# First outer products, the turn of q and the norm's small steps moved between engines in a four-layer block

**Trace summary.** The page is one execution under the profiler, slowest core; times in us unless marked ns, Lnnn a source line. Parts: engine busy times, 40 slices in busy tenths (PEclk is TensorE's granted clock), DMA queues, the critical chain, the costliest instruction groups (busy, mean ns, idle before and its releaser), DMA issues.

```text
span 336.7 us, 7032 instructions
## 1 busy us (share of the span) xinstructions
PE 328.7 (98%) x2626; PEld 320.4 (95%) x2626; DVE 218.2 (65%) x436; ACT 179.0 (53%) x284; POOL 206.8 (61%) x220
## 2 busy tenths in 40 slices
PE   6999899999999999999999999999999999999996
PEld 5888799999999999999999999999999999999996
DVE  4999999573644576967597673878398743522353
ACT  2359887352474368623866449563965226522232
POOL 4999689265883558737485757988694435333310
PEclk9999999999999999999999999999999999999999
DMA  5999999757542113220356741222120303042100
GB/s 148 331 412 389 234 216 212 153 133 238 154 136 65 33 29 106 61 66 0 98 156 189 228 134 40 62 64 53 28 78 20 96 16 95 31 81 54 41 33 31
DMA packets 27553, 39.95 MB, mean 119 GB/s; under 512 B 4288, under 2 KB 23424, under 8 KB 27520
## 3 DMA queue, kind: packets, MB, share of 16 engines
q1 hardware_dynamic: 26336, 32.93, 31.9%
q0 software_dynamic: 1152, 6.55, 9.6%
q10 hardware_dynamic: 32, 0.02, 0.0%
HBM read 38.12 MB, written 1.37 MB: 117 GB/s over the span
## 4 chain that ended last, share of the span: by engine, by line
PE 83%; DVE 10%; issue 4%; DMA 1%; DVEq 0%; ACT 0%; SPq 0%; ACTq 0%
PE U L981 48%; PE DN L1014 27%; DVE oc L1143 4%; PE M L846 3%; DVE prod L1136 2%; PE M L934 2%; DMA xs<-in_x 1%; DVE bstq L1094 1%; PE DN L889 1%; PE DN L890 1%; PE U L887 1%; PE U L890 1%; PE U L889 1%; PE DN L887 1%; DVE bst L1166 0%
## 5 line engine op out<-in xcount | busy, mean ns | idle before, releaser
L981 PE MATMUL U<-xT_hi,w_hi 128*128 128x256 f32 x488 | 127.2, 283 | 0.0
L981 PE MATMUL U<-xT_hi,w_lo 128*128 128x256 f32 x488 | 125.2, 280 | 0.0
L577 POOL TENSOR_TENSOR hT_lo<-av,hT_hi 128x512 fp32r<-128x512 f32 x55 | 75.7, 1376 | 55.8 <-ACT hT_hi L791 55.7
L981 PE MATMUL U<-xT_lo,w_hi 128*128 128x256 f32 x488 | 96.7, 280 | 0.0
L981 PEld LDWEIGHTS U<-xT_hi,w_hi 128*128 128x128 f32 x488 | 92.0, 189 | 0.6
L981 PEld LDWEIGHTS U<-xT_hi,w_lo 128*128 128x128 f32 x488 | 92.1, 189 | 0.2
L981 PEld LDWEIGHTS U<-xT_lo,w_hi 128*128 128x128 f32 x488 | 74.3, 188 | 0.0
L791 ACT ACTIVATE hT_hi<-av 128x512 fp32r<-128x512 f32 x60 | 37.9, 632 | 60.1 <-PE DN L1014 59.9
L1251 DVE TENSOR_TENSOR sil<-G,U 128x512 f32<-128x512 f32 x44 | 30.1, 684 | 56.0 <-PE U L981 48.9
L1014 PE MATMUL DN<-w_hi,hT_hi 128*128 128x256 f32 (+1 forms) x248 | 63.8, 290 | 0.1
L1014 PE MATMUL DN<-w_lo,hT_hi 128*128 128x256 f32 (+1 forms) x248 | 61.5, 281 | 0.0
(11 more groups left out here) (147 smaller groups left out, 481.0 us busy)
## 6 DMA issues: line engine op xcount, KB each, us to landing
G<-gate_rows SPq DMA_DIRECT2D x136, 64.0 KB, 2.1
w_raw<-in_w SPq DMA_DIRECT2D x8, 800.0 KB, 15.1
w_lo<-in_w POOLq DMA_DIRECT2D x8, 800.0 KB, 9.9
w_raw<-in_w SPq DMA_DIRECT2D x10, 512.0 KB, 4.3
G<-gate_rows SPq DMA_DIRECT2D x16, 128.0 KB, 3.1
tz<-taps_with_d SPq DMA_DIRECT2D x1, 1024.0 KB, 9.8
ct<-in_ctx_t SPq DMA_DIRECT2D x4, 256.0 KB, 4.9
out_x<-xs SPq DMA_DIRECT2D x8, 128.0 KB, 1.8
```

The lines of the kernel that those rows point to most:

```text
L577: pool.tensor_tensor(hT_lo[:, q % 2], av[:, q % AVR], hT_hi[:, q % 2].bitcast(F32), ALU.subtract).then_inc(hT_lo_ok, 1)
L981: mm = pe.matmul(dst, w[:, col + t * step:col + t * step + P], xp[:, n % 2, t, :], start=(i == 0), stop=(i == len(parts) - 1))
```

**Timings so far.**

| | before |
|---|---|
| median of 3 executions | 338.75 us (338.46 to 338.81) |
| the profiled execution, own time | 338.44 us |
| its span in the trace | 336.7 us |
| TensorE matmul busy | 328.7 us (98%) |
| VectorE busy | 218.2 us (65%) |
| ScalarE busy | 179.0 us (53%) |
| GpSimd busy | 206.8 us (61%) |
| TensorE's waits of over 0.1 us, longest | 2.4 (start), 0.9 (8.36 us), 0.7 (41.42 us), 0.5 (about 162 us) |
| first product by q on VectorE | starts at 11.03 us |

**Task.**

```python
x = x + tanh(g_xattn[0]) * conv_attn(ctx, ctx, _layernorm(x), ssm_kernel, D, 8)      # layer 0
x = x + tanh(g_ffn[0])   * moe64(_layernorm(x), ...)                                # top 6 of 64
x = x + tanh(g_xattn[1]) * wkv(8, 128, 256, time_decay, time_first, _layernorm(x), ctx)
x = x + tanh(g_ffn[1])   * moe8(_layernorm(x), ...)                                 # top 2 of 8

def conv_attn(k, v, q, ssm_kernel, D, head_dim):      # k = v = ctx, q = layernorm(x)
    kv = einsum("bhil,bhjl->bijhl", k_, v_)            # outer products, 8x8 for each head and step
    y = irfft(rfft(kv) * rfft(ssm_kernel))[..., :L]    # causal convolution along l (256 steps)
    out = y + kv * D
    return einsum("bijhl,bhil->bjhl", out, q_)

def _layernorm(x): return (x - mean(x)) / sqrt(var(x) + 1e-5)
```

**Patch.** The first taps, the four heads' rows of context and the D column are loaded ahead of x. The two outer products of v = 0 go from VectorE to GpSimd, ahead of the statistics' 1/std; VectorE makes those of v = 1, behind the patch and the first statistics. The turns of q stand ahead of units 3 and 13 where they stood ahead of 1 and 10. TensorE's 30 transposes at the start are 10. Adding epsilon and negating the mean go from VectorE to GpSimd in all three kinds of layer norm. In two steps the transpose of y stands ahead of a `down` that it stood behind.

```diff
-Z_DVE = ((0, 0), (0, 1))
+Z_DVE = ((1, 0), (1, 1))
-Q_TURN = (1, 10)
-WARM = 30
+Q_TURN = (3, 13)
+WARM = 10
...
             sp.dma_start(padded[:], conv_pad).then_inc(pad_in, 16)
-            x_piece(0)
-            x_piece(1)
             sp.dma_start(small[:, S_D:SMALL], small_d[:, S_D:SMALL]).then_inc(d_in, 16)
             windows(0, 2, toep_in[0], 0, P)
             sp.dma_start(cr0[:, :, 0:CTX_FIRST], ctx_rev[:, 0, :, 0:CTX_FIRST]).then_inc(ctx_in[0], 16)
+            x_piece(0)
+            x_piece(1)
...
             def rstd_q(p):
                 at = slice(TB * p, TB * (p + 1))
-                pool.wait_ge(qvar_ok, 2 * (min(p, len(Q_PIECES) - 1) + 1))
+                pool.wait_ge(qstep, 2 * Q_PIECES[min(p, len(Q_PIECES) - 1)][1])
+                pool.tensor_scalar(veq[:, at], mvq[:, at, 1], LN_EPS, None, ALU.add).then_inc(qvar_ok, 1)
+                pool.tensor_scalar(negmq[:, at], mvq[:, at, 0], -1.0, None, ALU.mult).then_inc(qvar_ok, 1)
+                pool.wait_ge(qvar_ok, 2 * (p + 1))
...
             def rstd(n):
+                pool.wait_ge(ln_step, 4 * (n + 1))
+                pool.tensor_scalar(ve[:], mv[:, :, 1], LN_EPS, None, ALU.add).then_inc(var_ok, 1)
+                if n > 0:
+                    pool.wait_ge(xn_ok, TB * n)
+                pool.tensor_scalar(negm[:], mv[:, :, 0], -1.0, None, ALU.mult).then_inc(var_ok, 1)
...
+            z_of(0)
             rstd_q(0)
             rstd_q(1)
-            for v in range(1, 6):
+            for v in range(2, 6):
                 z_of(v)
...
+                if q < QN and 0 <= p < 2 and g == QS[m + 1] - QS[m] - 1:
+                    yT(p)
                 if q == TURNED_AT + 1:
                     down(TURNED_AT - LAG)
                 if q >= LAG and q != TURNED_AT:
                     down(q - LAG)
                 if (m, g) in Y_BEHIND:
                     yT(Y_BEHIND[m, g])
-                if q < QN and 0 <= p < 2 and g == QS[m + 1] - QS[m] - 1:
-                    yT(p)
...
+            dve.wait_ge(const_ok, 5)
+            patch(0)
             stats_q(0)
             stats_q(1)
-            dve.wait_ge(const_ok, 5)
-            patch(0)
             dve.wait_ge(ctx_in[0], 16)
             for t in range(NT):
-                outer(dve, 0, t, z_dve)
+                outer(dve, 1, t, z_dve)
...
                 dve.wait_ge(ln_step, 4 * n + 2)
+                if n > 0:
+                    dve.wait_ge(rstd_ok, n)
                 dve.sem_inc(passed_dve, 1)
                 for i in range(TB):
                     dve.bn_aggr(mv[:, i, :], bst[:, i, :]).then_inc(ln_step, 1)
-                dve.wait_ge(ln_step, 4 * n + 4)
-                dve.sem_inc(passed_dve, 1)
-                if n > 0:
-                    dve.wait_ge(xn_ok, TB * n)
-                dve.tensor_scalar(ve[:], mv[:, :, 1], LN_EPS, None, ALU.add).then_inc(var_ok, 1)
-                dve.tensor_scalar(negm[:], mv[:, :, 0], -1.0, None, ALU.mult).then_inc(var_ok, 1)
```

More of the change, by code:

```diff
@@ L551, in rstd2 @@
             def rstd2(p):
+                pool.wait_ge(ln2_step, 4 * (p + 1))
+                pool.tensor_scalar(ve2[:], mv2[:, :, 1], LN_EPS, None, ALU.add).then_inc(var2_ok, 1)
+                if p > 0:
+                    pool.wait_ge(xn2_ok, TB * p)
+                pool.tensor_scalar(negm2[:], mv2[:, :, 0], -1.0, None, ALU.mult).then_inc(var2_ok, 1)
                 pool.wait_ge(var2_ok, 2 * (p + 1))
@@ L1098, in stats_q @@
                     dve.bn_aggr(mvq[:, b, :], bstq[:, b, :]).then_inc(qstep, 1)
-                dve.wait_ge(qstep, 2 * end)
-                dve.sem_inc(passed_dve, 1)
-                dve.tensor_scalar(veq[:, first:end], mvq[:, first:end, 1], LN_EPS, None, ALU.add).then_inc(qvar_ok, 1)
-                dve.tensor_scalar(negmq[:, first:end], mvq[:, first:end, 0], -1.0, None, ALU.mult).then_inc(qvar_ok, 1)
             def patch(hp):
@@ L1287, in stats2 @@
                 dve.wait_ge(ln2_step, 4 * p + 2)
+                if p > 0:
+                    dve.wait_ge(rstd2_ok, p)
                 dve.sem_inc(passed_dve, 1)
@@ L1290, in stats2 @@
                     dve.bn_aggr(mv2[:, i, :], bst2[:, i, :]).then_inc(ln2_step, 1)
[L1291 to L1296, removed]
             def scan(dst, src):
```

**After the run.** Slower: a run takes 2.0% more time than it did.

| | before | after |
|---|---|---|
| median of 6 executions of each | 338.71 us | 345.39 us |
| lowest to highest | 338.21 to 339.19 | 344.17 to 347.17 |
| ratio (95% interval) | | 1.0201 (1.0180 to 1.0223) |
| profiled execution, own time | 338.44 us | 345.68 us |
| its span | 336.7 us | 344.0 us |

The account below looks back on a forecast made before the run. TensorE was taken to bound the kernel, busy for 328.7 of 336.7 us. The sum was 338.75 + 2.75 (later second turn of q) - 0.3 (small steps) = 341.2 us, range 339.6 to 342.6.

Parts of the forecast that it names:

- the later turn of q: Second turn of q, unit 10 to 13: delays the first norm and TensorE's convolution behind it, 2.75 us later.
- I take this as even: At the front, VectorE loses four small operations but gets its first q later; no net gain or loss.
- the taps of the fifth unit: Front: the fifth unit waits for taps landing at 14.50 us, so starting convolutions some 2 us earlier gains little.
- the norm's delay: First layer norm output slips by 3.46 us, from 38.88 to about 42.3, behind ScalarE's ten weight passes.
- the old wait of 0.75 us for VectorE: TensorE's wait at the convolution behind the norm's turn disappears; that convolution starts at 44.2 instead of 41.42 us.
- The early start of the first convolution: Front: the first two convolutions can start some 2 us earlier; the gain was called small.
- Epsilon and sign on GpSimd and the earlier transpose of y: Later norms: VectorE is freed, and y's earlier turn costs nothing if y is ready; 0.3 us taken off.
- The strongest way to the other side: ScalarE is early enough and saved VectorE time removes the 0.75 us wait: 337.9 us; faster was given 0.10.

**Why the prediction was wrong.**

The direction was right, and so was the way in which the later turn of q delays TensorE. The size was not: 2.5 us slower were forecast, 6.7 were measured, outside the range of 339.6 to 342.6 us. Three terms were missing from the sum.

**The main cause** is the second transpose of q, moved from the tenth to the thirteenth convolution unit. ScalarE copies it in program order ahead of ten passes of 1.5 us over the expert weights and the first norm behind them, and TensorE can only wait for that norm: 3.6 us. With this move undone alone the changed kernel took 341.57 us for 345.39. With this move alone the kernel before took 342.48 us for 338.89. With the move kept, but ScalarE's first two passes made in its idle time ahead of the copies, it took 341.08 us. These three runs show it from three sides. The move alone was forecast at 2.75 us and cost 3.6.

**The step that failed, first: "I take this as even", of the front.** The prediction held that the new first 14 us would neither gain nor lose: the taps of the fifth unit land at 14.5 us in any case, and a later first q was evened out by four operations fewer on VectorE. Neither held. TensorE reached the fifth unit at 15.79 us without waiting for taps. VectorE's first product by q came at 14.92 us for 11.03, and VectorE then set the pace of the banks, so that TensorE reached the second turn at 28.19 us, not the 25.8 us that three units (3.46 us) alone would give. That is 2.35 us of the norm's delay of 5.8 us. The delay was forecast as 3.46 us, so the norm was put at 42.3 us and came at 44.7. I had noted that q would come later, and gave it no number.

The reason that I gave for the late q, the two outer products on GpSimd ahead of the first 1/std, is the smallest part of it. The rows of x are loaded behind the taps and the context, and VectorE's statistics end 2.4 us later (7.63 for 5.24), so that GpSimd's outer products, done at 7.92 us, hold up the 1/std by 0.4 us at most. The small steps on GpSimd and a slower power add to it: from the statistics to the first scaled rows of q it takes 2.51 us for 1.55; with these small steps alone in the kernel before, the first product came 0.84 us later and TensorE's turn of the norm 1.8 us later. The last part, up to 0.9 us, is TensorE, whose first matmuls ran at half pace: where they were over sooner, with the same loads and the same GpSimd, the first product came at 14.04 us. The load order and the shorter warm-up were not run alone, so their shares are read from the traces and not shown by a run.

**Second: the clock behind the wait.** The sum took the wait at its length and nothing for what follows. TensorE's granted clock fell to 0.61 and 0.53 in the 4 us behind it, and a convolution and the logits took 1.79 and 1.80 us for 1.10 and 1.00. With 30 unused transposes in the wait the kernel took 343.27 us for 345.39, though the wait for the norm ended only 0.24 us earlier; 1.1 us of the gain is seen in this stretch. The kernel before with the second turn alone moved shows the same slow matmuls (1.91 and 1.71 us).

**Third: gate rows that land late.** GpSimd waited 3.0 us for them at 92.9 us, 1.1 us before the change, and TensorE 1.45 us behind it. Nothing in the prediction stood for this. It stays when the second turn is put back: 1.3 us of TensorE's time, and most of the 2.2 us by which that kernel (ratio 1.0072) exceeds the kernel before with only epsilon, sign and the transpose of y changed (1.0008). Until 84 us these two are level. Moving 1.5 MB of loads behind the rows in the kernel with the second turn put back took this wait away and brought another of 1.7 us (ratio 1.0092 for 1.0072), so the collision of loads and rows is shown, and its cure is not. Why the changed front brings it on was not found.

**The account** on TensorE's stream, changed kernel minus before: 5.8 us at the norm's turn (45.84 for 40.02), 4.9 at the convolution behind it, as the old wait of 0.75 us for VectorE goes (46.33 for 41.42, this step came as forecast), 6.3 at the first expert product, by the clock (49.48 for 43.17), 6.0 at an expert product shortly before the last convolutions (72.48 for 66.51), then 1.45 for the gate rows and 0.4 for VectorE less 0.54 for a wait at 162 us that disappears: 7.3, the difference of the spans.

**What held, and a small miss.** The early start of the first convolution brought nothing. Epsilon and sign on GpSimd and the earlier transpose of y, for which 0.3 us were taken off, gained nothing: alone they took 339.05 us for 338.74, ratio 1.0008 (0.9999 to 1.0018), a delay of 1.8 us at the first norm that waits of TensorE further on took up. The strongest way to the other side, that ScalarE would be early enough, did not happen; ScalarE had no slack, as before the change its passes and the norm ran back to back and TensorE waited 0.17 us for the norm.

**What to carry to other kernels.**

An engine that runs back to back from one event to the wait of the bottleneck has no slack there, however low its busy share over the whole kernel (ScalarE: 53%). Whatever is moved later ahead of such a run moves the bottleneck by as much, less the waits behind it that this swallows. Give every term that is "taken as even" a number, and follow it to the next place where it adds to another, here the delay of the first q to that of the second turn. When loads change their order, follow each to its first reader: what moved back can matter more than what moved ahead. A new wait of some microseconds on TensorE is priced with the slow matmuls behind it, from a row at the lower clock.

**What the runs showed of the hardware.**

- After 3.6 us of waiting the granted clock was 0.61 and 0.53 for about 4 us, and back at 1.00 from 50 us on. With 30 unused transposes in the wait it stayed at 1.00, and the kernel was 2.1 us faster.
- In the first 12 us the changed kernel's matmuls were slow too: the first convolution took 2.04 us for 1.10, while the granted clock in the trace reads 1.00 there. How long this lasts varies from execution to execution: with the same front it was over by 10.35 us in one profiled execution and at 12.31 us in another, and the first product by q came at 14.04 and 14.92 us. The changed kernel made 10 transposes ahead (2.4 us) and then waited 2.3 us, the kernel before made 30 (5.1 us) and waited 0.9. So the column of the granted clock doesn't show everything near the start, and durations of like matmuls do. Whether the shorter warm-up is the cause wasn't tested.
- One operation on 128x2 elements on GpSimd, the power for 1/std, took 1.19 us at 8.61 us, beside VectorE's outer product, and 0.71 us two microseconds later, after it.
- Broadcast reads of gate rows (64 KB each) behind 2 MB of larger loads took up to 5.3 us to land; with 1.5 MB of these loads moved behind them, 2.3 us at most.
